# Attention on one core: chunks and side items in one ring of three PSUM banks, value products of two steps together, guard rows before the values

### What is the reference?

```python
idx = jnp.clip(pos[None, :] - pos[:, None], -MAX_REL, MAX_REL) + MAX_REL
rk2 = rel_k[idx]
rv2 = rel_v[idx]
attn1 = jnp.einsum('bhqd,bhkd->bhqk', q, k)
attn2 = jnp.einsum('bhqd,qkd->bhqk', q, rk2)
attn = jax.nn.softmax((attn1 + attn2) / scale, axis=-1)
w1 = jnp.einsum('bhqk,bhkd->bhqd', attn, v)
w2 = jnp.einsum('bhqk,qkd->bhqd', attn, rv2)
x = (w1 + w2).transpose(0, 2, 1, 3).reshape(B, S, E)
```

### What was edited?

The three banks (`again` twice, `item_acc`) become one ring of three, used in turn by chunks and items in program order; a product waits until the bank's last user was read. The two chunks of a step are now issued one after the other, and the value products of two steps follow the chunks of every even step. There are four probability tiles for three, and the running maximum waits for the maximum two chunks back. ScalarE evacuates `oacc` one step later. On GpSimd the first guard rows of a head come before its values are made, and the queue on SyncE loads the raw values before the stack of queries and keys.

```diff
-NPROB = 3
+NPROB = 4
+NRING = 3
...
+def ring_order(plan):
+    order = []
+    for f, (u, half, kt, item) in enumerate(plan):
+        order += [("chunk", 2 * f), ("chunk", 2 * f + 1)]
+        if item is not None:
+            order.append(("item", sum(st[3] is not None for st in plan[:f])))
+        elif half == 0 and kt == 9 and u % 2:
+            order.append(("unused", u))
+    assert len(order) % NRING == 0
+    return order
...
-        again = [ctx.enter_context(nc.psum_tensor(f"again{i}", [P, CH], F32)) for i in range(2)]
-        item_acc = ctx.enter_context(nc.psum_tensor("item_acc", [P, CH], F32))
+        ring = [ctx.enter_context(nc.psum_tensor(f"ring{i}", [P, CH], F32)) for i in range(NRING)]
...
+        def user_before(op):
+            n = place[op] - NRING
+            while n >= 0 and order[n][0] == "unused":
+                n -= NRING
+            return order[n] if n >= 0 else ("chunk", order[n][1] - 2 * NS)
...
                             if half == 0:
+                                load_values(j, u - 1)
                                 sp.wait_ge(pv_done, j * NS + u * STEPS + ONE)
                                 load_stack(sp, u - 1, bass.ds(j * HEADS * HD + (u - 1 + HEADS) * HD, HD))
-                                load_values(j, u - 1)
...
+                    def wait_until_read(op):
+                        kind, n = user_before(op)
+                        if kind == "chunk":
+                            pe.wait_ge(again_read, j * 2 * NS + NC + n + 1 + ONE)
+                        else:
+                            pe.wait_ge(item_act, j * ITEMS + NB + n + 1 + ONE)
...
-                        pe.wait_ge(again_read, j * 2 * NS + NC + 2 * f + c - 1 + ONE)
+                        wait_until_read(("chunk", 2 * f + c))
...
-                        pe.wait_ge(item_act, j * ITEMS + NB + n + ONE)
+                        wait_until_read(("item", n))
...
                     for f, st in enumerate(plan):
                         scores(f + 1, j)
                         maximum_chunk(f, 0)
-                        if f:
+                        maximum_chunk(f, 1)
+                        if f and f % 2 == 0:
+                            value_products(f - 2)
                             value_products(f - 1)
-                        maximum_chunk(f, 1)
                         if st[3]:
                             item_products(f)
+                    value_products(NS - 2)
                     value_products(NS - 1)
...
-                        if n and kt == 0:
+                        if n and kt == 1:
                             evacuate(n - 1)
...
                     for u in range(HEADS):
+                        guard_rows(1 + 2 * u, j)
                         make_values(u + 1, j)
-                        guard_rows(1 + 2 * u, j)
                         all_reduce(2 + 2 * u, j, u + 1)
...
-                        dve.wait_ge(again_read, before)
-                        nc.vector.tensor_tensor(here, here, again[c][:], ALU.max).then_inc(again_read, 1)
+                        dve.wait_ge(again_read, before + ONE)
+                        nc.vector.tensor_tensor(here, here, acc[:], ALU.max).then_inc(again_read, 1)
```

More of the change, by code:

```diff
@@ L362, in attention, with first_chunk_ring, chunk_ring, item_ring @@
         ITEMS = 2 * (NB + NV)
+        order = ring_order(plan)
+        place = {op: n for n, op in enumerate(order)}
+        assert (NB + NC) % NRING == 0 and [kind for kind, _ in order[-NRING:]] == ["chunk"] * NRING
+        def first_chunk_ring(n):
+            return ring[(NB + n) % NRING]
+        def chunk_ring(f, c):
+            return ring[place["chunk", 2 * f + c] % NRING]
+        def item_ring(n):
+            return ring[place["item", n] % NRING]
+        def user_before(op):
[3 more added lines that the diff above has]
+            return order[n] if n >= 0 else ("chunk", order[n][1] - 2 * NS)
         def items_before(f):
@@ L454, in _ @@
                     store_values(j * 2 * HEADS + 2 * HEADS, j * HEADS + HEADS - 1, 1)
+                    load_values(j, HEADS - 1)
                     sp.wait_ge(pv_done, j * NS + NS + ONE)
                     load_stack(sp, HEADS - 1, bass.ds(j * HEADS * HD + (2 * HEADS - 1) * HD, HD))
-                    load_values(j, HEADS - 1)
                 store_band_values(NH // HEADS * ITEMS + NB + NV, NH // 2)
@@ L472, in scores_of, with band_products @@
                 return mm
-            def band_products(w0, w1):
+            def band_products(acc, w0, w1):
                 for w in range(w0, w1):
                     mm = nc.tensor.matmul(
-                        item_acc[:, (w - w0) * 2 * KT:(w - w0 + 1) * 2 * KT].rearrange("p (h t) -> p h t", h=2),
+                        acc[:, (w - w0) * 2 * KT:(w - w0 + 1) * 2 * KT].rearrange("p (h t) -> p h t", h=2),
                         ktab[0 if w < PAD else 1][:, W - 1 - w:W - 1 - w + P],
@@ L480, in band_products, with value_band_products @@
                 return mm
-            def value_band_products(o0, o1, pair):
+            def value_band_products(acc, o0, o1, pair):
                 win = pwin[pair]
                 def product(g, o, t0, t1, w, first, last):
-                    cols = item_acc[g * VG:g * VG + HD, (o - o0) * 2 * KT:(o - o0 + 1) * 2 * KT]
+                    cols = acc[g * VG:g * VG + HD, (o - o0) * 2 * KT:(o - o0 + 1) * 2 * KT]
                     return nc.tensor.matmul(cols.rearrange("p (h t) -> p h t", h=2)[:, :, t0:t1], vtab[:, w, :],
@@ L506, in _ @@
                 for n, (_, w0, w1) in enumerate(BAND_ITEMS):
-                    if n:
-                        pe.wait_ge(item_act, n + ONE)
-                    band_products(w0, w1).then_inc(item_rdy, 1)
+                    if n >= NRING:
+                        pe.wait_ge(item_act, n - NRING + 1 + ONE)
+                    band_products(ring[n % NRING], w0, w1).then_inc(item_rdy, 1)
                 pe.wait_ge(stack_in[0], STACK_INC + ONE)
                 for n, (half, kt, c) in enumerate(chunks):
-                    if n >= 2:
-                        pe.wait_ge(again_read, n - 1 + ONE)
+                    if n < NRING:
+                        pe.wait_ge(item_act, NB - NRING + n + 1 + ONE)
+                    else:
+                        pe.wait_ge(again_read, n - NRING + 1 + ONE)
                     a = half * HALF + c * CH
-                    scores_of(again[c], a, a + CH, 0, kt, KS).then_inc(again_rdy, 1)
+                    scores_of(first_chunk_ring(n), a, a + CH, 0, kt, KS).then_inc(again_rdy, 1)
                 def scores(f, j=None):
@@ L540, in maximum_chunk @@
                             pe.wait_ge(stack_in[nxt], (j * STACK_INC + (STACK_INC * 2 if nxt == 0 else STACK_INC)) + ONE)
-                        pe.wait_ge(again_read, j * 2 * NS + NC + 2 * f + c - 1 + ONE)
+                        wait_until_read(("chunk", 2 * f + c))
                         a = half * HALF + c * CH
-                        scores_of(again[c], a, a + CH, nxt, kt, KS).then_inc(again_rdy, 1)
+                        scores_of(chunk_ring(f, c), a, a + CH, nxt, kt, KS).then_inc(again_rdy, 1)
                     def value_products(f):
@@ L570, in item_products @@
                                 pe.wait_ge(qband_in, j * 2 * QBAND_INC + QBAND_INC * (2 + u // 2) + ONE)
-                            mm = band_products(w0, w1)
+                            mm = band_products(item_ring(n), w0, w1)
                         else:
@@ L575, in item_products @@
                                 pe.wait_ge(window_rdy, j * HEADS * NW + (u // 2) * 2 * NW + ONE)
-                            mm = value_band_products(w0, w1, (u // 2 + 1) % 2)
+                            mm = value_band_products(item_ring(n), w0, w1, (u // 2 + 1) % 2)
                         mm.then_inc(item_rdy, 1)
@@ L591, in _ @@
                 for n, (kind, w0, w1) in enumerate(VALUE_ITEMS):
-                    pe.wait_ge(item_act, passes * ITEMS + NB + n + ONE)
-                    value_band_products(w0, w1, 1).then_inc(item_rdy, 1)
+                    if n < NRING:
+                        pe.wait_ge(again_read, passes * 2 * NS + NC - NRING + n + 1 + ONE)
+                    else:
+                        pe.wait_ge(item_act, passes * ITEMS + NB + n - NRING + 1 + ONE)
+                    value_band_products(ring[n % NRING], w0, w1, 1).then_inc(item_rdy, 1)
             @block.scalar
@@ L598, in _ @@
                     act.wait_ge(item_rdy, n + 1 + ONE)
-                    nc.scalar.activation(band[0][:, :, :, w0:w1], item_acc[:, 0:(w1 - w0) * 2 * KT].rearrange(
+                    nc.scalar.activation(band[0][:, :, :, w0:w1], ring[n % NRING][:, 0:(w1 - w0) * 2 * KT].rearrange(
                         "p (w h t) -> p h t w", h=2, t=KT), ACT.Copy).then_inc(item_act, 1)
@@ L604, in _, with copy_values @@
                 act.wait_ge(zeroed, ZEROS + ONE)
-                def copy_values(o0, o1, products):
```

(29 more changed lines are left out.)

### Where does the old version spend its time?

How to read it: one execution, slowest core, us unless ns; L and a number is a source line. 1 busy time by engine, 2 the same in 40 slices (tenths; PEclk the granted TensorE clock), 3 DMA queues, 4 the chain that set the end, 5 groups by cost and what they waited for, 6 DMA issues and landing times. The chain is left out here.

```text
span 4458.5 us, 90684 instructions
## 1 busy us (share of the span) xinstructions
PE 3762.3 (84%) x30091; PEld 2192.0 (49%) x30396; DVE 2786.1 (62%) x5240; ACT 2077.9 (47%) x3009; POOL 825.7 (19%) x497
## 2 busy tenths in 40 slices
PE   7589999999999999999974579959969895499990
PEld 4234444434434444443431368837834453389990
DVE  6567777877777787777762644353245546357773
ACT  6256665656666566666640232222222322236662
POOL 0422222222222222222210000000000000333335
PEclk9599999999999999999996689979989996799995
DMA  6311111101101111110115010000000000426663
GB/s 220 116 42 37 29 32 30 38 25 38 36 25 35 32 35 28 38 35 25 31 44 153 12 60 20 19 19 1 0 22 0 0 0 1 145 104 227 227 213 118
DMA packets 188618, 257.73 MB, mean 58 GB/s; under 512 B 72169, under 2 KB 147785, under 8 KB 182409
## 3 DMA queue, kind: packets, MB, share of 16 engines
q1 hardware_dynamic: 170781, 173.84, 13.4%
q0 software_dynamic: 17376, 78.13, 5.0%
HBM read 196.40 MB, written 68.29 MB: 59 GB/s over the span
## 5 line engine op out<-in xcount | busy, mean ns | idle before, releaser
L790 DVE TENSOR_TENSOR att_kmax<-att_kmax,again 128x512 f32<-128x512 f32 x1980 | 1326.6, 684 | 278.6 <-PE again L470 261.9
L662 ACT ACTIVATE att_prob<-score 128x1024 f32<-128x1024 f32 x1024 | 1043.4, 1023 | 544.9 <-DVE score L818 333.6
L470 PE MATMUL again<-att_q,att_k 96*128 96x512 bf16 (+3 forms) x2508 | 856.3, 369 | 39.4 <-DVE att_kmax L786 17.4
L557 PE MATMUL oacc<-att_prob,att_v 128*32 128x256 f32 (+1 forms) x8704 | 679.2, 390 | 0.0
L470 PE MATMUL score<-att_q,att_k 128*128 128x512 bf16 (+3 forms) x2129 | 571.7, 354 | 101.1 <-DMA att_q<-att_glo 58.1
L470 PEld LDWEIGHTS again<-att_q,att_k 96*128 96x128 bf16 x2508 | 217.5, 98 | 662.6 <-DVE att_kmax L790 416.8
L557 PEld LDWEIGHTS oacc<-att_prob,att_v 128*32 128x32 f32 x8704 | 218.3, 110 | 360.3 <-issue 332.2
L1869 POOL DMA_INDIRECT slots<-moe_xtok,places x64 | 64.1, 1002 | 1565.6 <-ACT moe_xtok L2056 1546.4
L715 POOL PARTITION_ALL_REDUCE att_allmax<-att_kmax x66 | 214.1, 3244 | 721.0 <-DVE att_kmax L790 678.3
L470 PEld LDWEIGHTS score<-att_q,att_k 128*128 128x128 bf16 x2434 | 225.6, 102 | 213.2 <-issue 100.8
L772 DVE TENSOR_TENSOR again<-again,att_band 128x147 f32<-128x147 f32 (+2 forms) x726 | 206.4, 284 | 160.0 <-PE again L470 157.7
(11 more groups left out here) (265 smaller groups left out, 6590.9 us busy)
## 6 DMA issues: line engine op xcount, KB each, us to landing
att_qband<-q_parts SPq DMA_DIRECT2D x216, 64.0 KB, 2.2
att_q<-q_parts SPq DMA_DIRECT2D x216, 64.0 KB, 2.2
att_k<-k_late SPq DMA_DIRECT2D x216, 64.0 KB, 2.2
att_k<-k_early SPq DMA_DIRECT2D x216, 64.0 KB, 2.2
slots<-in_blank SPq DMA_DIRECT2D x1, 9984.0 KB, 33.1
moe_xg<-slots SPq DMA_DIRECT2D x39, 256.0 KB, 2.9
results<-moe_y SPq DMA_DIRECT2D x39, 256.0 KB, 2.2
ffn_wb<-router_rows SPq DMA_DIRECT2D x64, 128.0 KB, 3.4
```

Source lines behind the costliest of these rows:

```text
L470: mm = nc.tensor.matmul(out[:, c - a:d - a], k[early][u][0:rows, kt * P:(kt + 1) * P], q[u][0:rows, c:d], start=True, stop=True)
L557: mm = nc.tensor.matmul(oacc[g * VC:(g + 1) * VC, a - g * QG:b - g * QG], v[u % 2][:, early, kt * VC:(kt + 1) * VC], prob[f % NPROB][:, a: ...
L662: nc.scalar.activation(prob[f % NPROB][:], score[f % 2][:], ACT.Exp, scale=0.25).then_inc(exp_done, 1)
L790: nc.vector.tensor_tensor(here, here, again[c][:], ALU.max).then_inc(again_read, 1)
```

### How fast was the old version?

| what | before |
|---|---|
| median of three runs | 4452.39 us |
| the profiled execution, its time and span | 4460.93 us, span 4458.5 us |
| 128 steps (one pass), between two reductions on GpSimd at 1201.72 and 1461.58 us | 259.9 us |
| 1200 to 1800 us: TensorE busy | 560.66 of 600 us, granted clock 0.95 |
| 1200 to 1800 us: VectorE busy | 461.02 of 600 us |
| 1200 to 1800 us: ScalarE busy | 369.33 of 600 us |
| band items (L476), whole run | 195.0 us in 176 items, 1.11 us each |
| value items (L487), whole run | 137.8 us in 68 items, 2.03 us each |

### What was expected?

In the attention loop no single engine was taken as full, TensorE and VectorE taking turns at the limit. Savings of 55, 50 and 50 us summed to 155 us less, giving 4300 us, 8 in 10 between 4215 and 4385 us.

### Faster or slower?

Run time went down by 3.0%.

The changed kernel takes 4321.78 us (median of 4 runs, 4319.03 to 4325.75), against 4451.99 us before (4447.47 to 4465.85): the ratio is 0.9703, 95% interval 0.9686 to 0.9721, 130 us less. The profiled execution took 4321.64 us.

What follows compares the result with a forecast made beforehand.

Steps and rivals of the forecast that it cites:

- Guard rows first: In the attention loop, TensorE's scores no longer wait for the guard transfer: 41.5 us in 1700 us, about 50 us saved.
- Paired value products: On TensorE, 512 of 1024 visits to the value products go, 0.2 us each: 100 us at most, 55 counted.
- VectorE stays at 1.67 us: In steps with both window additions, VectorE sets the pace, 1.67 us between pairs of maxima, and keeps it.
- The third bank: One more chunk waits ahead of VectorE, which lost 207.0 us to late chunks in 1700 us; a quarter counted, about 50.
- The way to the other side: In the shared ring, doubled products leave VectorE without a chunk; 0.1 us more per step gives about 4550 us; slower: 0.06.
- ScalarE's late copies: With items, chunks and ScalarE's copies in one ring, a late copy holds the next chunk; part of the 4550 us case.

### Why was the prediction right?

**The main cause of the 130 us is the guard rows, which no longer come late and hold TensorE up.** Moved forward alone, with nothing else changed, they made the kernel 87 us faster (4371.68 us against 4459.05 in the same runs, ratio 0.9799); the change with only their old order put back took 4485.66 us, 0.5% slower than before. The forecast of 4300 us, 4215 to 4385, held the measured 4321.78. It added three parts, one for each edit, and these were the right ones; all three sizes were off, and that the sum came so near is in part luck.

**Guard rows first: forecast 50 us, measured 87.** The forecast was that TensorE's scores no longer stand waiting for the transfer of the guard rows. The wait itself was sized well: apart from one wait ahead of the loop, 58.1 us in 25 waits with the longest 8.2, the loop had 49.9 us of it, one wait in each of 24 heads. The step that failed is that the wait was counted as standing time and nothing more. Behind most of these waits the granted clock fell: behind one of 1.7 us it was 0.56 from 1430 to 1435 us, with value products of 1.08 us for 0.64.

What that cost is read from the 24 heads, each against the mean of the same head in the trace with the guard rows first. Four kept the clock at 1.00 in both halves; they waited 1.2 to 2.2 us and were 1.3 to 2.4 us longer, the wait and no more than 0.2 us besides. In the other 20 a half had 0.92 to 0.97; they waited 1.6 to 3.1 us and were 3.4 to 5.3 us longer. All 24 together were 94 us longer, 50 of waiting and 44 behind it; duration times (1 minus clock) over these heads, an estimate of what the lower clock took, gives 48. The whole trace with the guard rows moved is 99 us shorter, the median 87. What decides whether the clock falls stays open: it stayed up behind a wait of 2.2 us and fell behind one of 1.6. No run held the clock by itself.

The Trainium skill, "TensorE: Matmul & The Clock Gate", in its section "HAM oscillation — how this bites in real kernels", tells of a kernel whose waits for DMA, about 3 to 5 us by the page, let the clock fall, so that the next work starts at the lower level. This trace agrees that such a wait can let the clock fall, but its waits of 1.6 to 3.1 us were enough in 20 heads and not in all, and behind the wait that ended at 1426.57 us the next work still started at the higher level (granted clock 1.00 from 1426 to 1427 us, 0.77 from 1427 to 1428, then 0.50).

**Why the guard rows were late** is shown: the queue issued 18 stack loads (9.6 us) ahead of the raw values, GpSimd made the values from these ahead of the guard rows, and the score of the half's end waited for the guard transfer. Either end of this chain cut alone gave the whole gain: the kernel before took 4368.40 us with only GpSimd's order changed and 4370.46 us with only the queue's. The chain runs 32 to 34 us from ScalarE's evacuation of `oacc` to the score, about a half head, so a faster TensorE only waits longer: in the change with the old order the waits grew from 37.7 to 81.4 us over 18 of them.

**Paired value products: forecast 55 us, measured about 16.** The forecast was 0.2 us on each of the 512 visits to the value products that are left out, and it counted about half of that. On two plain steps a visit left out saves 0.15 us (2.93 us for 3.08). The larger fault is the share of steps in which it counts. In the windowed steps VectorE stays at 1.67 us, as forecast; but in a half without items VectorE is busy 24.20 of 26.28 us, so the half went from 26.48 to 26.29 us only. With the pairing taken out of the changed kernel it took 4337.62 us. By the ratios the difference is 8 us and not clear of the intervals (0.9686 to 0.9721 and 0.9702 to 0.9739); the traces, 244.03 us a pass and 246.54, put it at 20 us.

**The third bank: forecast 50 us, measured 34.** That is the kernel with guard rows first and the ring, but the value products unpaired, against the guard rows first alone: 4337.62 and 4371.68 us (23 us between their two profiled runs). It was forecast as a quarter of VectorE's waits for chunks, and these are not where it came from: in one pass they are 22.7 us with two banks and 23.1 with three. What fell are the halves of a head with many side items, those with value items from 33.11 to 32.45 us and those with eight band items from 31.41 to 30.82, and the maxima ahead of the loop, by 6 us; halves with three band items became 0.4 to 0.5 us longer. The bank is worth more than that as a condition of the pairs: with two banks for the loop's chunks, and the chunks in a row and the paired products kept, the kernel took 4492.20 us, since each chunk waited for a maximum and the doubled products behind it left VectorE without chunks.

**The three parts do not add, as the forecast had it.** With the guard rows' old order kept, the third bank and the pairs together cost 27 us (4485.66 against 4459.05), where 105 of gain had been counted for them; with the guard rows first they gain 43 us by the ratios (0.9799 and 0.9703), 50 by the medians.

**The way to the other side** that was named, that the doubled products leave VectorE without a chunk, for 4550 us, is what happens with two banks (4492.20 us). With three it doesn't come about: VectorE's waits for chunks were 24.5 us in a pass, for 23.1 with the products unpaired. ScalarE's late copies, the other half of that fear, held nothing: no wait of TensorE from 600 to 2200 us names one.

So 155 us was forecast from parts of 50, 50 and 55 us, and 130 came from one of 87, one of 34 and one of about 16 (these add to 137, since the kernel before took 4459.05 us in those runs and 4451.99 in the first); the errors went opposite ways.

### What carries over to other kernels?

- Follow a short DMA wait on the busiest engine back through every engine it came through: here a load queued behind 18 others held a preparation on GpSimd, which held two rows, which held TensorE. Cutting the chain at either of the two places tried was enough, and as long as it stood the savings on TensorE counted for nothing.
- Size such a wait with the steps behind it, by the granted clock in small windows, and not by the gap alone.
- When work is put in larger pieces, give the engine that it feeds one more buffer first: here chunks in a row and paired products took 4321.78 us with three banks and 4492.20 us with two.

### What was not expected of the hardware?

- An ordinary operation of GpSimd behind a reduction over the partitions starts about 7 us after the reduction's row ends (7.09 us before `att_ghi` after, put down to "issue"). Before, where the values came first, they began 10.5 us after the issue of their raw load (1215.56 to 1226.05) although loads of this kind land in 2.0 to 3.2 us, and long after the reduction had ended; so these 7 to 8 us seem to be paid once the wait is over and not during it. The ends of GpSimd's rows are rough in this profile, and no run isolates this.
- Maxima with the operands ready overlap: two in a row take 1.27 to 1.34 us at 0.68 each, and a run of 15 takes 9.06 us with three banks, 0.60 each, against 10.41 us with two.
